# One hand-written order from the last expert item to the first masked self items, with the first masked item's scores inside the last expert item

**Trace summary.** The page is one execution under the profiler, slowest core; times in us unless marked ns, Lnnn a source line. Parts: engine busy times, 40 slices in busy tenths (PEclk is TensorE's granted clock), DMA queues, the critical chain, the costliest instruction groups (busy, mean ns, idle before and its releaser), DMA issues.

```text
span 421.9 us, 15161 instructions; the slowest of 8 cores (416.9 to 421.9 us)
## 1 busy us (share of the span) xinstructions
PE 362.7 (86%) x5954; PEld 292.0 (69%) x5954; DVE 265.9 (63%) x894; ACT 204.1 (48%) x525; POOL 83.4 (20%) x164
## 2 busy tenths in 40 slices
PE   6889997879989998789999999878778887878786
PEld 5666665668856656569999899756556765655576
DVE  6489886656668887862542622568755437876642
ACT  6335544435535454356556656445443452444354
POOL 5322222122211231210100200112221131221110
PEclk9699999989969999999999999999989999999899
DMA  4543445300433466400000101111220022222100
GB/s 98 115 113 92 106 101 135 116 2 13 91 101 96 121 165 157 123 2 2 3 0 2 39 9 32 39 41 40 49 56 15 2 55 61 47 64 48 38 3 25
DMA packets 61633, 25.48 MB, mean 60 GB/s; under 512 B 50555, under 2 KB 57212, under 8 KB 61564
## 3 DMA queue, kind: packets, MB, share of 16 engines
q1 hardware_dynamic: 60732, 24.26, 23.3%
q10 hardware_dynamic: 832, 0.26, 0.3%
HBM read 10.08 MB, written 0.26 MB: 25 GB/s over the span
## 4 chain that ended last, share of the span: by engine, by line
issue 63%; PE 14%; POOL 11%; SPq 3%; ACT 3%; DVE 3%; DMA 2%; ACTq 0%; POOLq 0%; DVEq 0%
POOL XB L521 3%; POOL RSTD L515 3%; POOL PARTS L526 3%; SPq L330 3%; PE OB L1581 2%; PE T L1567 2%; PE MB L1557 2%; DMA W<-weights 1%; ACT PT L1159 1%; PE OB L1547 1%; PE A L1402 1%; DMA QKS<-PARTS 1%; PE A L1378 1%; PE T L1519 1%; POOL GATE L596 1%
## 5 line engine op out<-in xcount | busy, mean ns | idle before, releaser
L682 DVE TENSOR_REDUCE NEGM<-S 128x4 f32<-128x308 f32 (+1 forms) x144 | 79.2, 569 | 11.4 <-PE S L1462 6.4
L515 POOL TENSOR_TENSOR RSTD<-VE,NHALF 128x1 f32<-128x1 f32 x55 | 30.1, 548 | 197.3 <-DVE VE L640 188.0
L1159 ACT ACTIVATE PTC<-T 77x512 f32<-77x512 f32 x72 | 38.7, 588 | 51.9 <-PE T L1525 51.9
L1159 ACT ACTIVATE PT<-T 128x512 f32<-128x512 f32 x72 | 39.1, 594 | 33.4 <-PE T L1497 18.9
L689 DVE RECIPROCAL REC<-OB 128x128 f32<-128x128 f32 x36 | 34.3, 953 | 28.7 <-PE OB L1547 28.4
L526 POOL TENSOR_TENSOR PARTS<-QK,PARTS 128x256 bf16<-128x256 f32 x36 | 24.1, 669 | 126.7 <-ACT PARTS L1201 126.7
L1214 ACT ACTIVATE PT<-T,COL 128x128 f32<-128x128 f32 x112 | 32.1, 369 | 20.9 <-PE T L1567 20.9
L1581 PE MATMUL OB<-W,PT 128*128 128x128 f32 x264 | 35.7, 278 | 2.4 <-ACT PT L1214 1.7
L1166 ACT ACTIVATE XT<-A,COL 128x128 f32<-128x128 f32 x53 | 24.3, 458 | 26.0 <-PE A L1378 26.0
L1567 PE MATMUL T<-XT,W 128*128 128x128 f32 x272 | 36.0, 277 | 0.0
L1581 PEld LDWEIGHTS OB<-W,PT 128*128 128x128 f32 x264 | 32.1, 192 | 3.6 <-ACT PT L1214 2.2
(11 more groups left out here) (174 smaller groups left out, 684.6 us busy)
## 6 DMA issues: line engine op xcount, KB each, us to landing
QKS<-PARTS SPq DMA_DIRECT2D x212, 64.0 KB, 2.0
W<-weights SPq DMA_DIRECT2D x31, 256.0 KB, 3.6
X<-x SPq DMA_DIRECT2D x1, 320.0 KB, 3.8
ROW<-rows SPq DMA_DIRECT2D x1, 320.0 KB, 3.2
TILE<-tiles SPq DMA_DIRECT2D x1, 320.0 KB, 3.2
QKS<-PARTS ACTq DMA_DIRECT2D x4, 64.0 KB, 2.1
ROW<-rows SPq DMA_DIRECT2D x1, 256.0 KB, 3.4
out<-X SPq DMA_DIRECT2D x4, 64.0 KB, 1.6
```

The source lines that it names most:

```text
L515: nc.gpsimd.tensor_tensor(RSTD[:, p:p + 1], VE[:, p:p + 1], NHALF[:, :], ALU.pow).then_inc(sem["x_rstd"], 1)
L682: nc.vector.tensor_reduce(neg_part(it, 0)[:, u % 2, u // 2:HH:2], S_BANK[u % 2][:, 0:4 * it.keys].rearrange("p (h k) -> p h k", h=4), AX.X ...
L1159: nc.scalar.activation(probs(it)[0:it.keys, 4 * u:4 * u + 4, :].rearrange("p h s -> p (h s)"), T_BANK[u % 2][0:it.keys, :], ACT.Exp, scale ...
```

**Starting point.**

| | before |
|---|---|
| median of 3 runs | 423.62 us |
| the profiled execution, its own time | 423.66 us |
| its span, slowest core (5) | 421.9 us |
| spans of the eight cores | 416.9 to 421.9 us |
| PE busy | 362.7 us (86%) |
| DVE busy | 265.9 us (63%) |
| ACT busy | 204.1 us (48%) |
| granted clock of TensorE, mean of core 5 | 0.968 |

**Computes.**

```python
# layer 1, feed-forward: 8 experts, the two best of each row mixed
h1 = gelu(einsum('nd,efd->enf', hf, fc1_w) + fc1_b)
eo = einsum('enf,edf->end', h1, fc2_w) + fc2_b
x = x + (eo[two best] * gates).sum
# layer 2, self attention: 16 heads of 8, a block mask made from batch 0, and a causal one
q, k, v = split(layernorm(x) @ qkv_w.T)
scores = einsum('bhqd,bhkd->bhqk', q, k) / sqrt(D)
scores = where(allowed_pos, scores, NEG); scores = where(causal, -inf, scores)
x = x + einsum('bhqk,bhkd->bhqd', softmax(scores), v) @ sa_out_w.T + sa_out_b
```

**Patch.** For the last expert item, PE issues the scores of item 31 for u=0 behind fc2 of expert 5 and those for u=2 behind fc2 of expert 6, inside the item. DVE takes the first two row maxima before `mix` of expert 6. Steps 30 and 31 are replaced on DVE, ACT and PE by one list each, `crossing`; `turned_scores(p, 0)` is split in two functions, with the turning of the maxima between them. GpSimd and the DMA queue keep their order.

```diff
--- before.py
+++ after.py
@@ -348,6 +348,9 @@
         BRIDGE = next(it.n for it in ITEMS if it.kind == "ffn") + 1
         BRIDGED = range(BRIDGE, BRIDGE + 3)
+
+        LAST_MOE = max(it.n for it in ITEMS if it.kind == "moe")
+        CROSSING = range(LAST_MOE + 1, LAST_MOE + 3)
         GATES = FIRST_FEED + 1
         GATES_BRIDGED = range(GATES, GATES + 4)
@@ -1022,6 +1025,30 @@
                 row_max(q, 0)
                 row_max(q, 1)
+            def crossing():
+                last, p, q, r, t = (item(LAST_MOE + k) for k in (0, 2, 3, 4, 5))
+                for k in range(2):
+                    split_maxima(p, k)
+                finish(last)
+                moments(t, 0)
+                copy_maxima(p)
+                moments(t, 1)
+                moments(t, 2)
+                spread_v(r)
+                row_max(q, 0)
+                normalise(t)
+                for u in range(1, 4):
+                    row_max(q, u)
+                for k in range(2):
+                    split_maxima(q, k)
+                copy_maxima(q)
+                reciprocals(p)
+                weigh(p)
+                residuals(t)
+                row_max(r, 0)
+                row_max(r, 1)
+                spread_v(t)
+
             for n in STEPS:
                 if n in BRIDGED:
                     if n == BRIDGE:
@@ -1030,6 +1057,10 @@
                 if n in GATES_BRIDGED:
                     if n == GATES:
                         gates_bridge()
+                    continue
+                if n in CROSSING:
+                    if n == CROSSING[0]:
+                        crossing()
                     continue
                 cur, nxt, far, old = item(n), item(n + 1), item(n + 2), item(n - 1)
                 new, prev = AFTER.get(n - 1), AFTER.get(n - 2)
@@ -1126,6 +1157,10 @@
                     key_means(new)
                 if kind_is(cur, "moe"):
                     for e in range(4, E - 1):
+                        if n == LAST_MOE and e == 6:
+                            row_max(far, 0)
+                            row_max(far, 1)
+                            quarter = 2
                         mix(cur, e)
                 routes(n, False)
                 if far and far.att:
@@ -1287,6 +1322,14 @@
                 first_parts(r)
                 mid_parts(r)
+            def crossing():
+                p, t = item(LAST_MOE + 2), item(LAST_MOE + 5)
+                for u in range(4):
+                    exps(p, u)
+                turned(t)
+                first_parts(t)
+                mid_parts(t)
+
             for n in STEPS:
                 if n in BRIDGED:
                     if n == BRIDGE:
@@ -1527,6 +1574,23 @@
                         if i == 3:
                             last.then_inc(sem["st_psum"], 1)
+            def masked_turned_stacks(it, u):
+                wait(pe, *at("exp_done", it.n, u))
+                masks(it, T_BANK, True)
+                for i in range(4):
+                    for a in range(2):
+                        nc.tensor.matmul(T_BANK[a][:, i * S:(i + 1) * S], stack_of(it, u + a, i, 1, S),
+                                         stack_of(it, u + a, i, 0, S), start=False, stop=False, skip_group_check=True)
+
+            def masked_turned_picks(it, u):
+                wait(pe, *all_to("mT_ready", it.n))
+                for i in range(4):
+                    for a in range(2):
+                        last = nc.tensor.matmul(T_BANK[a][:, i * S:(i + 1) * S], PICK[HALF * a:HALF * (a + 1), 2 * i + u // 2, :],
+                                                MT[HALF * a:HALF * (a + 1), it.n % 2, :], start=False, stop=True, skip_group_check=True)
+                        if i == 3:
+                            last.then_inc(sem["st_psum"], 1)
+
             def turn_maxima(it):
                 wait(pe, *all_to("m_parts", it.n))
                 wait(pe, *all_to("mT_ready", it.n - 1))
@@ -1768,6 +1832,29 @@
                 turn_maxima(p)
                 scores(q, 0)
+            def crossing():
+                last, p, q, r, t = (item(LAST_MOE + k) for k in (0, 2, 3, 4, 5))
+                fc2(last, E - 1)
+                project_v(r)
+                scores(q, 0)
+                wait(pe, *all_to("hid_done", last.n))
+                masked_turned_stacks(p, 0)
+                turn_maxima(p)
+                masked_turned_picks(p, 0)
+                keep_busy(12, M_BANK, 3 * S)
+                turned_scores(p, 2)
+                sums(p, 0)
+                sums(p, 1)
+                turn_x(t)
+                scores(q, 2)
+                sums(p, 2)
+                sums(p, 3)
+                turn_maxima(q)
+                project(t)
+                probs_times_v(p)
+                scores(r, 0)
+                project_v(t)
+
             for n in STEPS:
                 if n in BRIDGED:
                     if n == BRIDGE:
@@ -1921,6 +2012,10 @@
                             turn_x(new)
                         if e == 5:
                             project(new)
+                        if n == LAST_MOE and e >= 6:
+
+                            wait(pe, *at("hid_done", n, NC * 6))
+                            scores(far, 2 * (e - 6))
                     routes(n)
                 if not kind_is(cur, "moe"):
                     finish(old)
@@ -1948,10 +2043,7 @@
                     if kind_is(cur, "ffn"):
                         fc2(cur, 0)
                     routes(n)
-                if far and far.att:
-                    if kind_is(cur, "moe"):
-
-                        wait(pe, *at("hid_done", n, NC * (E - 2)))
+                if far and far.att and n != LAST_MOE:
                     for u in range(2 if early(far) and cur and not kind_is(cur, "moe") else 0, 2 if late_pair(far) else 4):
                         scores(far, u)
```

**Predicted.** No engine is full at the change; a PE-DVE chain of score pairs and row maxima sets the pace. The last fc2 comes 1.1 us earlier and nearly all reaches the end: 423.6 - 1.1 = 422.5 us, range 421.2 to 424.0 us.

**Outcome.** Change in run time: -0.39%.

The kernel with the change took 421.67 us (median of 20 runs, 419.92 to 434.16) beside 423.42 us (median of 20, 422.07 to 434.70) for the kernel before: 0.9961 times the time, 95% interval 0.9948 to 0.9974, or 1.65 us (1.1 to 2.2 us) saved. In some executions one die (four of the eight cores) or both ran at a lower granted clock and the whole took 433 us or more; they are left out of the ratio, which is why it gives 1.65 us where the medians lie 1.75 us apart, and of the times given for the experiments, where they were frequent and where the passage in the trace is the measure instead.

The account below looks back on a forecast made before the run.

Parts of the forecast that it names:

- the first maxima start 1.7 us earlier: Behind fc2 of expert 5, VectorE: item 31's first row maxima can start near 266.7 us instead of 268.44.
- expert matmuls fill the wait: TensorE, last expert item: fc1 of expert 7 and fc2 of expert 6 fill the 1.48 us wait between score pairs.
- the list's later projection and residuals of item 34 give part back: Steps 30 and 31: item 34's work behind item 32's maxima gives part back; 1.0 to 1.3 us gained where general order resumes.
- item 34's scores have slack: Item 34's residuals go from 277.20 to about 280.4 us; its scores, at 288.31 us, have about 2 us of slack.
- nearly all of the gain reaches the end: Masked items behind the list run in the old order, one chain; nearly all the gain arrives: 423.6 - 1.1 = 422.5 us.
- The last fc2 was put 1.1 us earlier: End of the last expert item, TensorE: last fc2, bound by its own gelu, at 269.2 us instead of 270.33.
- The list's middle: Item 32's maxima turned near 278.2 us instead of 279.76; item 33's first maxima at about 280.9 instead of 282.16.
- the written list for steps 30 and 31 decides how much of the gain survives: Behind the last fc2: what follows in the new list decides how much survives; 1.0 to 1.3 us gained at its end.
- The way to the slower side: Item 34's later residuals and stacks could end the kernel at about 424.8 us; chance of slower by over 0.2%: 0.15.
- queued transfers or a low clock in gaps of the list: Behind item 34's later residuals transfers queue, or gaps in the crossing lower the granted clock: end at about 424.8 us.

**Why the prediction was right, and where it was off.**

**The main cause.** The passage is the stretch from the mix of expert 4 in the last expert item to the residual add of item 32, the second masked one. In the kernel before, TensorE waited 1.48 us between the two pairs of scores of item 31, the first masked one, for the row maxima of the first pair. With the pairs inside the last expert item, fc1 of expert 7 and fc2 of expert 6 run in that wait, so both the last fc2 and the second maxima come 1.36 us earlier, and the passage takes 23.96 instead of 25.30 us on every core. With this move alone it took 23.93 us; with the hand-written list alone 25.32 us. Both sides of the move are needed: with both pairs early but no expert matmuls between them the passage took 25.3 us again; with the wait filled by the last fc2 but the pairs left late, 25.3 us on the cores at full clock. The last mix on VectorE stands behind the second maxima and needs the last fc2: it starts 5.83 or 5.84 us behind the mix of expert 4 in the three kernels that gained (the whole change, the same without its 12 filler matmuls, the move alone) and 7.19 to 7.22 us in the four others (before among them), and on cores at full clock the passage ends 18.10 to 18.13 us behind it in all seven.

**Right.** The prediction had these steps. That the first maxima start 1.7 us earlier and that expert matmuls fill the wait: 1.79 us measured (1.74 instead of 3.53 us behind the start of fc2 of expert 5). That the list's later projection and residuals of item 34 give part back: the changed kernel turns item 32's maxima 0.45 us earlier than the one with the move alone (12.97 against 13.42 us from the mix of expert 4), is 0.28 us ahead where the attention of item 31 is divided by its sums (14.92 against 15.20), and level at item 31's add (17.04 against 17.03), since the residuals (0.41 us) and the copy of v of item 34 stand in that stretch of VectorE. That item 34's scores have slack: its residuals came 2.89 us later and its scores still 1.34 us earlier. That nearly all of the gain reaches the end: 1.34 us at item 32, 1.33 us at item 34, 1.35 us at the last add of the kernel, on cores with no low clock in between.

**Mis-sized.** The last fc2 was put 1.1 us earlier, bound by its own gelu; it came 1.36 us earlier, and its line carries no wait: it follows the second pair of scores in TensorE's own row. The four gelus of expert 7 took 1.14 us and were over at 266.76 us, 0.13 us ahead of that fc2. So the passage gave 1.34 us where 1.0 to 1.3 us was forecast. The list's middle was put too late as well: item 33's first maxima were to start 1.26 us earlier, and started 1.66 us earlier.

**Wrong as reasoning, without harm to the sum.** The prediction held that the written list for steps 30 and 31 decides how much of the gain survives. It decides nothing in the passage: with the old order of these steps behind the moved scores, the gain is the same to 0.03 us.

**The way to the slower side.** The prediction feared queued transfers or a low clock in gaps of the list. Neither came in the changed kernel: item 34's scores were not late, and the granted clock was 1.00 in the passage on all eight cores, with its 12 fillers and without them (23.96 us both ways). The danger was real for this passage, though: when only the last fc2 was moved, the clock fell to half on six of eight cores within 1 us behind a gap of 1.59 us.

**The time.** 422.5 us was forecast, 421.67 us measured: 1.65 us less than before by the ratio, where the passage explains 1.35 us. The interval of 1.1 to 2.2 us holds both. In the profiled executions six of eight cores of the kernel before had a low clock within 40 us behind the passage and five of them a second such stretch between 380 and 400 us; in the changed one it was three and none. But with the moved scores alone, and the same passage, it was six and two. So the remaining 0.3 us is left open, and no run here ties it to the change. It is also part of the 0.83 us between forecast and measurement; of the rest 0.2 us is the kernel before, 423.42 instead of 423.62 us, and about 0.25 us the passage.

**What to carry to other kernels.**

Where an engine waits between two halves of a job for another engine to empty the first, put independent work that it has to do anyway between the halves, and move the job ahead into that work rather than pull later work into the wait. Check both of the things that the next stage joins: bringing one of two inputs earlier moved the wait from one instruction to another (1.48 + 0.61 us became 0.40 + 1.59 us) and the end by nothing. And measure a passage between two instructions that both kernels have: in the kernel before it repeated to 0.03 us on eight cores, where the times of whole executions spread over 3 us.

**What the runs showed of the hardware that was not expected.**

With only the last fc2 moved, between the two pairs of item 31's scores, TensorE stood idle for 1.59 us, shortly behind a wait of 0.40 us, and on six of eight cores the clock fell to 1.2 GHz within 1 us of the end of that gap (one profiled execution); this cost 0.8 to 2.2 us (passages of 26.14 to 27.51 us against 25.3 us). In the kernel before the same passage had waits of 1.48 and 0.61 us with the second pair of scores, fc2 of the last expert and ten small matmuls on zeros between them, and no core lost clock in it; nor did any in the changed kernel or in the other four experiments, one of which had a single gap of 1.27 us there (the changed kernel without its fillers). The waits sum to 1.99 us with only the last fc2 moved and to 2.09 us in the kernel before, so the sum alone does not tell; what else is needed these runs do not show. The same program met it on some cores and not on others. The Trainium skill, "TensorE: Matmul & The Clock Gate", section "What's actually happening", says that a monitor sets the clock by how busy the array has been recently, and knows the two levels of 1.2 and 2.4 GHz; the trace agrees with the levels, with 0.50 of full clock in nearly all of the 7 us behind the gap on core 4 (0.56 as their mean) and 1.00 on core 7, and with the monitor in so far as the fall came just behind the gap.

Such a stretch also falls in places that no change touched. In the kernel before (core 5, then core 4, the same 13 us):

```profile
303.00:316.00 13.00, 10.08 (x187) 7.25 (x179) 8.58 (x33) 5.32 (x13) 2.43 (x5) 0.87 0.23 52
```

```profile
303.00:316.00 13.00, 10.27 (x216) 7.11 (x220) 8.19 (x31) 6.01 (x13) 3.29 (x6) 1.00 0.29 62
```

From the add of item 34 to that of item 38 core 5 takes 27.49 us and core 4 takes 26.38 us: 1.1 us for one stretch, nearly as much as the whole change saves, and different from core to core and from execution to execution.
